# One GpSimd addition moved from head 7 to head 3 in a two-layer attention kernel

**Trace summary.** The page is one execution under the profiler, slowest core; times in us unless marked ns, Lnnn a source line. Parts: engine busy times, 40 slices in busy tenths (PEclk is TensorE's granted clock), DMA queues, the critical chain, the costliest instruction groups (busy, mean ns, idle before and its releaser), DMA issues.

```text
span 573.5 us, 11485 instructions
## 1 busy us (share of the span) xinstructions
PE 552.1 (96%) x4182; PEld 344.5 (60%) x4182; DVE 426.9 (74%) x771; ACT 350.8 (61%) x694; POOL 472.8 (82%) x231
## 2 busy tenths in 40 slices
PE   8999998999999999999999899899999999999996
PEld 7865554666665665566766565466666566555554
DVE  5789986676677796677678788667668777776686
ACT  4526668666666557766567555866666555665772
POOL 3608899899999998989999998988999999989600
PEclk8999999999999999999999999999999999999999
DMA  8450133324234323213333422332323432351112
GB/s 302 98 124 18 40 84 85 80 64 91 56 92 114 76 65 84 67 42 81 85 75 110 102 58 58 84 77 67 90 56 95 112 75 66 84 155 31 30 38 93
DMA packets 34487, 47.37 MB, mean 83 GB/s; under 512 B 13248, under 2 KB 25024, under 8 KB 34432
## 3 DMA queue, kind: packets, MB, share of 16 engines
q1 hardware_dynamic: 34336, 46.52, 33.1%
q10 hardware_dynamic: 96, 0.13, 0.1%
HBM read 7.74 MB, written 2.20 MB: 17 GB/s over the span
## 4 chain that ended last, share of the span: by engine, by line
PE 81%; DVE 6%; POOL 5%; ACT 4%; issue 2%; DMA 1%; DVEq 0%; ACTq 0%; POOLq 0%
PE score_q L1077 21%; PE acc L1103 19%; PE score_t L1057 19%; PE misc L1131 11%; POOL psums L604 5%; PE acc L1120 4%; DVE max_part L784 3%; ACT probs L717 2%; PE acc L1131 1%; DVE rden L804 1%; PE score_t L1131 1%; PE acc L1185 1%; PE score_q L1057 1%; ACT v_next L662 1%; DVE qk L912 1%
## 5 line engine op out<-in xcount | busy, mean ns | idle before, releaser
L784 DVE TENSOR_REDUCE max_part<-score_q 128x1 f32<-128x512 f32 x512 | 329.8, 684 | 117.2 <-PE score_q L1077 115.3
L717 ACT ACTIVATE probs<-score_t 128x512 f32<-128x512 f32 x496 | 283.3, 600 | 188.7 <-PE score_t L1057 182.5
L604 POOL TENSOR_TENSOR psums<-psums,probs 128x1024 f32<-128x1024 f32 x154 | 367.0, 2383 | 21.6 <-ACT probs L717 1.6
L1077 PE MATMUL score_q<-k_stack,q_stack 96*128 96x512 f32 x512 | 217.1, 428 | 3.4 <-DVE max_part L784 3.0
L1057 PE MATMUL score_t<-q_stack,k_stack 97*128 97x512 f32 x496 | 203.4, 412 | 6.4 <-ACT probs L717 5.9
L1077 PEld LDWEIGHTS score_q<-k_stack,q_stack 96*128 96x128 f32 x512 | 96.3, 189 | 70.9 <-issue 30.9
L1103 PE MATMUL acc<-probs,v_now 128*32 128x256 f32 x2048 | 137.2, 385 | 0.7 <-DVE head_out L828 0.7
L1057 PEld LDWEIGHTS score_t<-q_stack,k_stack 97*128 97x128 f32 x496 | 94.0, 190 | 47.8 <-ACT probs L717 35.5
L604 POOL TENSOR_TENSOR psums<-probs 128x1024 f32<-128x1024 f32 x30 | 71.5, 2383 | 29.9 <-ACT probs L717 26.7
L1103 PEld LDWEIGHTS acc<-probs,v_now 128*32 128x32 f32 x2048 | 53.8, 109 | 63.9 <-issue 37.3
L623 POOL TENSOR_TENSOR xs<-probs,xs 128x512 f32<-128x512 f32 x1 | 1.3, 1276 | 28.1 <-ACT probs L770 28.1
(11 more groups left out here) (140 smaller groups left out, 428.9 us busy)
## 6 DMA issues: line engine op xcount, KB each, us to landing
q_stack<-qk_hi SPq DMA_DIRECT2D x62, 128.0 KB, 2.4
k_stack<-qk_hi SPq DMA_DIRECT2D x62, 128.0 KB, 2.4
attn<-head_out SPq DMA_DIRECT2D x124, 64.0 KB, 2.1
q_stack<-qk SPq DMA_DIRECT2D x31, 128.0 KB, 2.4
k_stack<-qk SPq DMA_DIRECT2D x31, 128.0 KB, 2.4
rden<-inverse_denominators SPq DMA_DIRECT2D x26, 128.0 KB
v_now<-v_next SPq DMA_DIRECT2D x6, 512.0 KB, 3.2
xs<-in_x SPq DMA_DIRECT2D x4, 512.0 KB, 6.2
```

The lines of the kernel that those rows point to most:

```text
L604: nc.gpsimd.tensor_tensor(total, probs[:, 0, :] if a == 1 else total, probs[:, a, :], ALU.add).then_inc(sum_done, 1)
L717: nc.scalar.activation(probs[:, c, HALF * u:HALF * u + HALF], score_bank(i, h, c, u)[:, :], ACT.Exp, scale=SCALE).then_inc(exp_done, 1)
L784: nc.vector.tensor_reduce(max_part[:, h % 2, piece:piece + 1], score_q[(UNITS * h + k) % MAXBANKS][:, :], AX_X, ALU.max, negate=True).then ...
L1077: nc.tensor.matmul(score_q[g % MAXBANKS][:, :], q_stack[0:PARTS, slot, P * c:P * c + P], k_stack[0:PARTS, slot, HALF * u:HALF * u + HALF], ...
```

**Starting point.**

| | us |
|---|---|
| median of 3 runs | 575.24 |
| lowest, highest | 574.99, 575.79 |
| the profiled execution's own time | 575.38 |
| its span in the profile | 573.5 |
| TensorE (PE) busy | 552.1 (96%) |
| GpSimd (POOL) busy | 472.8 (82%) |
| VectorE (DVE) busy | 426.9 (74%) |
| ScalarE (ACT) busy | 350.8 (61%) |

**Reference program.**

```python
B, C, H, W = (2, 256, 32, 32)
NUM_HEADS = 8
D_K = C // NUM_HEADS                                   # 32
...
attn = jnp.einsum('bhct,bhcs->bhts', q, k) * SCALE     # 1024 x 1024 a head
attn = jax.nn.softmax(attn, axis=-1)
out = jnp.einsum('bhts,bhcs->bhct', attn, v)
...
x = x + _L0_conv_ref(_gn(x), ...)
x = x + _L1_conv_ref(_gn(x), ...)
```

**Patch.** The fourth entry of `SUMS` goes from 4 to 5 and the last from 7 to 6, in the first three iterations. In head 3 GpSimd does five additions (six chunks) and TensorE multiplies two chunks and `psums` by ones; in head 7 GpSimd does six additions (seven chunks) and TensorE multiplies one chunk and `psums`. The sum of the list stays 50.

```diff
-SUMS = [6, 6, 6, 4, 7, 7, 7, 7]
+SUMS = [6, 6, 6, 5, 7, 7, 7, 6]
 LAST_SUMS = [6, 6, 6, 5, 6, 5, 6, 4]
```

**Estimate beforehand.** The prediction took TensorE, 96% busy, to bound the kernel. It took 3.1 us of waits from 575.24 us, giving 572.1, and gave back 0.1 for stray stalls: 572.2 us, range 571.2 to 573.3.

**Effect.** New time over old: 0.995, so faster.

The changed kernel took 572.28 us (median of 5 runs, 571.82 to 574.01) against 575.32 us for the kernel before in the same comparison (median of 5, 574.99 to 577.07). The ratio is 0.995, with a 95% interval of 0.9934 to 0.9965: faster by half a per cent, or 3.0 us. The profiled execution took 571.82 us with a span of 570.0 us, 3.5 us less than the span before.

What follows compares the result with a forecast made beforehand.

Steps and rivals of the forecast that it cites:

- the whole wait goes: After head 7, three iterations: `psums` whole near 313.8, over 1.5 us ahead of TensorE, so all 3.1 us of waits go.
- the addition put into head 3 costs GpSimd no delay: Head 3: the 2.4 us addition falls into 2.54 us of idle time; head 4 starts at most 0.2 us late.
- heads 5 to 7 start as before: GpSimd after head 4: 0.24 us idle ahead of head 5 takes up head 4's delay, so later starts stay unchanged.
- TensorE's product by ones, moved from after head 3 to after head 7 and put at about 0.5 us, cancels: TensorE: one chunk more after head 7, one less after head 3, about 0.5 us each, cancelling over an iteration.
- new stalls cost 0.1 us: VectorE's and ScalarE's work shifts with TensorE's, so 0.1 us is given back for stray new stalls.
- The other side: Heads 4 to 6: unabsorbed head 3 addition makes TensorE wait some 0.5 us more an iteration, 576.7 us; slower by over 0.2%: 0.03.

**Why the prediction was right.**

The main cause: GpSimd adds up chunks of `probs` into `psums`, and TensorE multiplies `psums` by ones for the softmax denominators. GpSimd was about 1 us late with the sum of head 7 at the end of each of three iterations, and TensorE, the engine that bounds the kernel, stood still for it. The list of waits showed 3.1 us of that before and none after, and the time fell by 3.0 us, from 575.32 to 572.28. With only the last addition of that sum cut to 8 of 1,024 columns, and TensorE's work untouched, the kernel took 571.96 us, against 575.48 for the kernel before beside it.

- That the whole wait goes: right. In the second iteration GpSimd had the sum 1.76 us before TensorE ended its values product, and 2.0 us before TensorE took it; the forecast was over 1.5. The wait was mis-sized: from the start of one product to the next the three stops cost 3.7 us, and the row's 3.1 counts only from the listed end of the product ahead.
- That the addition put into head 3 costs GpSimd no delay: right. It filled 2.54 us of idle time, and head 4 began no later. The Trainium skill, "GPSIMD Engine Reference", section 3.1, has 4,497 ns for such an addition of 2,048 elements a partition. The traces agree: 8 elements took 203 ns and 1,024 took 2,384, which is 2.15 ns more for each element; carried on to 2,048 elements, that gives an estimate of about 4.6 us.
- That heads 5 to 7 start as before: missed by a little. GpSimd started head 5 0.28 us earlier. A stop of 0.36 us within head 4, which the prediction did not count, was gone, and the 0.24 ahead of head 5 became the usual gap of 0.17, because TensorE had one ones-product less after head 3 and the exponentials of head 4 came sooner. With the addition in head 3 alone, the sum of head 7 came after a period shorter by 0.22 and 0.26 us in two iterations, and the kernel took 574.68 against 575.48 us. So the half in head 3 speeds GpSimd up as well; in the whole change it was not needed: with head 7's addition removed alone, the waits for `psums` were gone as well.
- That TensorE's product by ones, moved from after head 3 to after head 7 and put at about 0.5 us, cancels: missed in part. It costs 0.43 us where it was added. Where it was removed, TensorE saved 0.88 us over three iterations, and not 1.3: with head 7's addition removed alone the kernel took 572.9 us, where three full products above the change would be 573.6. Each time, 0.05 us was lost again by the end of the next head, and 0.17 and 0.11 us near the end of head 7 in the second and third iteration.
- That new stalls cost 0.1 us: too small in the one trace of the changed kernel. The list of waits of the matmuls shows nothing new, its waits for exponentials and for maxima changed by at most 0.1 us. But a weight load of TensorE waited 0.23 us for a maximum of VectorE, which had itself waited 0.69 us for a transfer of denominators. This stop and a smaller loss in the third iteration cost the 0.17 and 0.11 us above. Both were absent with head 7's addition removed alone. What in the addition of head 3 would bring them, no run shows.
- That the sum came out so close is in part luck. The terms as the traces have them are 3.7 us for the three stops, less 1.3 for the three products added after head 7, plus 0.9 for those taken away after head 3: 3.3 us, which is what the trace became shorter by, from the first to the last `psums` product. The prediction had 3.1 for the stops, nothing for the products and 0.1 given back. The medians differ by 3.0 us, and single runs of one kernel spread by about 2.

The other side, a backlog that carries the addition of head 3 into heads 4 to 6, did not appear: with that addition alone and none taken away, the kernel still got faster.

The Trainium skill, "Perfetto Trace Analysis", section "Optimization Strategies", says that when the matmul engine waits for others, the engines that block the critical path are to be optimised. The trace agrees, and adds that GpSimd needs no less work for that: it blocked TensorE in only three places, and its busy time was 472.8 us before and is 472.8 us after.

**What to carry to other kernels.**

When a second engine gathers a backlog over several stages and the bounding one waits for it at the end, look for the last place where the second engine was idle. Work moved from behind that place to ahead of it was free for GpSimd here, 2.54 us of idle time taking an addition of 2.4. Whether head 6 or head 7 gave the addition up made little difference: 571.74 us and 572.28.

The wait row of the bounding engine, not the busy share of the other one, pointed to the gain. Its 3.1 us was a rough size: measured from start to start, the stops were 3.7 us. And it doesn't see everything: with the addition in head 3 alone, the row stayed at 3.0 us and the kernel still took 0.8 us less, because TensorE had less to do and GpSimd came sooner too.

**What the runs showed of the hardware that was not expected.**

The start of the kernel ran at different clocks in different executions, although all these kernels do the same there. The granted clock of TensorE over three stretches of 5 us, first of the kernel with the addition of head 7 alone removed, then of the one with head 6 in its place (us, TensorE busy and its instructions, granted clock, DMA share, GB/s):

```profile
0.00:5.00 5.00, 3.96 (x22) 1.00 0.64 215
5.00:10.00 5.00, 2.71 (x23) 1.00 0.95 333
10.00:15.00 5.00, 4.29 (x29) 1.00 0.79 319
```

```profile
0.00:5.00 5.00, 3.96 (x21) 1.00 0.65 217
5.00:10.00 5.00, 3.06 (x18) 0.78 0.94 331
10.00:15.00 5.00, 5.00 (x27) 0.54 0.79 320
```

A mean of 1.00 is the level of 2.4 GHz throughout; 0.54 is nearly all at 1.2 GHz. Before the fall TensorE had run its first warm-up products and then stood idle, 1.73 us in the slower of the two and 1.81 us in the other, whose clock is 1.00 in all three rows. So the length of this idle time does not tell the two apart. The 28 warm-up products behind that took 5.99 us in the one and 3.37 in the other:

```profile
8.90 3.37 PE L1185 MATMUL acc<-warm 128*128 128x128 f32 x28
```

```profile
9.12 5.99 PE L1185 MATMUL acc<-warm 128*128 128x128 f32 x28
```

The first `psums` product came at 64.97 us in the one and at 63.47 in the other. These 1.5 us are half of the effect under study, so the stretches of single executions are compared from that product on; a difference of their spans holds the start as well.
